# Leaving out the products on the identity whose results nothing reads

## The diff under test

All five groups of products on the identity that no result uses are left out, with the two helpers that issue them. Waits, order and everything else stay as they were.

```diff
-                def keep_warm(n, bank=WARM_BANK):
-                    for _ in range(n):
-                        nc.tensor.matmul(P[:, bank, 0:CH], IDN[:, :], IDN[:, :], start=True, stop=True)
-                def keep_warm_beside(n, bank):
-                    for _ in range(n):
-                        nc.tensor.matmul(P[:, bank, TOK:TOK + CH], IDN[:, :], IDN[:, :], start=False, stop=False,
-                                         skip_group_check=True)
 ...
                     if it == 0:
                         x_by_feature(it - 3)
-                        keep_warm(3, WARM_LATER)
                     if full_task(it):
                         scores(it)
 ...
                     if any_task(it):
                         key_values(it)
-                    if it == -1:
-                        keep_warm(4)
-                    if it == 0:
-                        keep_warm_beside(3, ATTN_BANK)
                     if any_task(it + 1):
                         logits(it + 1)
                     if it == -1:
                         pe.wait_ge(col_ready, 1)
-                        keep_warm(4, WARM_LATER)
 ...
                 pe.wait_ge(consts, IDENTITY)
-                keep_warm(WARM_UP)
                 for it in ITERATIONS:
                     layers(it)
```

More of the change, by code:

```diff
@@ L27 @@
 NW = 2 * QBLK
-WARM_UP = 10
 LN_EPS = 1e-5
@@ L66 @@
 START_BANK, TABLES_BANK = 2, 4
-WARM_BANK, WARM_LATER = 3, 4
 def full_task(t):
```

## What the kernel has to compute

```python
def reference(...):                      # x: 4 sequences x 1024 tokens x 128 features, f32
    x = L0_attn_x
    x = x + _layernorm(_L0_attn_ref(_layernorm(x), ...))   # six layers
    x = x + _layernorm(_L0_ffn_ref(_layernorm(x), ...))    # three blocks, each two linear maps with LoRA
    return x

# one of the six layers; 16 heads of 8 features, chunks of 128 tokens
q, k, v = (out @ W + b for W, b in ...)
Qp, Kp = (concat([exp(u - nrm), exp(-u - nrm)]) for ...)   # u = x @ omega, nrm = 0.5 * sum(x * x)
a   = causal linear attention(Qp, Kp, v)                   # scores within a chunk, a running state before it
h1  = _layer_norm(out + a @ Wo + bo)
out = _layer_norm(h1 + relu(h1 @ W1 + bf1) @ W2 + bf2)
```

## Where the time went without the edit

| what | before |
|---|---|
| median of 3 runs | 319.25 us (319.19 to 320.79) |
| the profiled execution | 319.46 us |
| its span, slowest core | 317.7 us |
| spans of the eight cores | 315.1 to 317.7 us |
| mean granted clock of TensorE | 0.992 to 0.999 |
| TensorE busy (matrix products) | 300.8 us, 95% |
| VectorE, ScalarE, GpSimd busy | 77%, 67%, 51% |
| chain that ended last | TensorE 85%, VectorE 6%, ScalarE 3% |
| chain up to 50 us | products of L510 (identity) 12.8% |

### Profiler output for the unedited kernel

The page is one execution under the profiler, slowest core; times in us unless marked ns, Lnnn a source line. Parts: engine busy times, 40 slices in busy tenths (PEclk is TensorE's granted clock), DMA queues, the critical chain, the costliest instruction groups (busy, mean ns, idle before and its releaser), DMA issues.

```text
span 317.7 us, 15331 instructions; the slowest of 8 cores (315.1 to 317.7 us)
## 1 busy us (share of the span) xinstructions
PE 300.8 (95%) x6483; PEld 257.9 (81%) x6483; DVE 243.2 (77%) x615; ACT 214.3 (67%) x463; POOL 163.1 (51%) x225
## 2 busy tenths in 40 slices
PE   7998999999999999999999999999999999799993
PEld 7876988888988888888888888888888777678882
DVE  4789688688788788788788778778898759837765
ACT  2566876876876877876877876787865776453440
POOL 3514556553756553756553765563855352034432
PEclk9999999999999999999999999999999999989999
DMA  7331011021001021011022011022000000000000
GB/s 116 122 101 66 11 52 38 2 71 61 12 22 37 3 70 64 8 53 38 2 70 67 5 54 38 2 70 70 3 2 5 2 2 3 4 2 0 0 2 33
DMA packets 4630, 10.99 MB, mean 35 GB/s; under 512 B 652, under 2 KB 2004, under 8 KB 4564
## 3 DMA queue, kind: packets, MB, share of 16 engines
q1 hardware_dynamic: 4032, 9.66, 9.6%
q10 hardware_dynamic: 532, 0.37, 1.1%
HBM read 9.76 MB, written 0.26 MB: 32 GB/s over the span
## 4 chain that ended last, share of the span: by engine, by line
PE 85%; DVE 6%; issue 4%; ACT 3%; POOL 1%; POOLq 0%; DVEq 0%; ACTq 0%
PE banks L707 13%; PE banks L534 8%; PE banks L624 7%; PE banks L687 7%; PE banks L632 7%; PE banks L555 6%; PE banks L641 6%; PE banks L571 5%; PE banks L601 4%; PE banks L659 4%; PE banks L588 4%; PE banks L694 3%; PE banks L650 3%; PE banks L510 2%; PE banks L606 2%
## 5 line engine op out<-in xcount | busy, mean ns | idle before, releaser
L1412 DVE TENSOR_TENSOR scores_masked<-banks,causal 128x1024 f32<-128x1024 f32 x44 | 53.7, 1224 | 6.8 <-PE banks L534 4.9
L707 PE MATMUL banks<-w_ffn,ff_feat 128*128 128x128 f32 x352 | 49.6, 286 | 0.7 <-ACT ff_feat L1165 0.7
L707 PEld LDWEIGHTS banks<-w_ffn,ff_feat 128*128 128x128 f32 x352 | 42.3, 191 | 8.7 <-issue 7.6
L1883 POOL TENSOR_TENSOR ln_rstd<-ln_var_eps,minus_half 128x2 f32<-128x2 f32 x22 | 16.9, 769 | 52.6 <-DVE ln_var_eps L1445 52.4
L1081 ACT ACTIVATE lines_squares<-banks,b_qk 128x256 f32<-128x256 f32 x92 | 36.3, 475 | 5.2 <-PE banks L606 4.8
L1165 ACT ACTIVATE ff_feat<-banks,tables_by_feature 128x256 f32<-128x256 f32 x88 | 36.7, 475 | 4.5 <-PE banks L694 3.7
L1887 POOL TENSOR_TENSOR ln_rstd<-ln_var_eps,minus_half 128x2 f32<-128x2 f32 x22 | 21.6, 982 | 34.0 <-DVE ln_var_eps L1456 33.9
L1103 ACT ACTIVATE phi_k<-banks 128x512 f32<-128x512 f32 x24 | 14.4, 598 | 25.7 <-PE banks L624 25.7
L534 PE MATMUL banks<-phi_q_by_parity,phi_k 32*64 32x128 f32 x1408 | 28.0, 279 | 1.0 <-issue 1.0
L1509 DVE TENSOR_TENSOR state<-state,kv_of_own_head 128x128 f32<-128x128 f32 x90 | 27.1, 301 | 2.2
L1095 ACT ACTIVATE phi_q_by_parity<-banks,other_head_bias 128x512 f32<-128x512 f32 x44 | 27.7, 686 | 0.0
(11 more groups left out here) (159 smaller groups left out, 771.2 us busy)
## 6 DMA issues: line engine op xcount, KB each, us to landing
w_ffn<-packed_w_ffn SPq DMA_DIRECT2D x6, 512.0 KB, 4.2
layer_rows<-packed_layer_rows SPq DMA_DIRECT2D x5, 512.0 KB, 3.7
w_attn<-packed_w_attn SPq DMA_DIRECT2D x5, 256.0 KB, 2.6
x_in_tok<-x SPq DMA_DIRECT2D x4, 128.0 KB, 6.2
q_int<-packed_q_int SPq DMA_DIRECT2D x1, 384.0 KB, 3.0
lora_a<-packed_lora_a SPq DMA_DIRECT2D x1, 384.0 KB, 3.3
q_bias_rows<-packed_q_bias SPq DMA_DIRECT2D x1, 384.0 KB, 3.4
layer_rows<-packed_layer_rows SPq DMA_DIRECT2D x1, 320.0 KB, 8.1
```

What stands on the lines that cost most here:

```text
L707: ins = nc.tensor.matmul(chunks("W2", t)[:, s, :], Y[:, t % 2, f, CH * s:CH * s + CH], WD[:, l, f, :], start=(first and s == 0 and f == ti ...
L1412: nc.vector.tensor_tensor(SM[:, 2 * pair:2 * pair + 2].rearrange("p g f s a i -> p (g f s a) i"), P[:, 2 * pair:2 * pair + 2, :].rearrange ...
```

## Measured

Change in run time: +1.4%.

| | before | products left out |
|---|---|---|
| median (lowest to highest), 4 runs each | 319.22 us (319.03 to 320.79) | 325.0 us (324.17 to 325.56) |
| ratio to before, 95% interval | | 1.0143 (1.0107 to 1.018) |
| profiled execution, its span | 319.46 us, 317.7 us | 325.56 us, 323.7 us |
| spans of the eight cores | 315.1 to 317.7 us | 318.8 to 323.7 us |

What follows compares the result with a forecast made beforehand. The prediction took a latency chain between TensorE and other engines to bound the start, with early delays reaching the end in full. It summed 319.25 - 2.4 saved + 4.1 lost to about 320.9 us, range 318.0 to 323.5 us.

Steps and rivals of the forecast that it cites:

- What bounds the start: Around the change: a latency chain in which TensorE and the other engines take turns sets the time.
- a delay there reaches the end one for one: Behind the start TensorE is busy almost throughout, so a delay of the early iterations was carried in full to the end.
- The low clock until about 17 us: Start of the kernel: without the first group, real work runs at 1.2 GHz, held there by holes; 4.1 us lost.
- The logits: Early logits (1.12 us) and scores (1.14 us): twice as long at the low clock, plus 2.3 us.
- The projections, values and transposes: Between logits and scores: about 3 us on the chain, doubling to show some 1.8 us, the rest under ScalarE's queries.
- 2.4 us saved by the array time that comes free: Start: real transposes 1.0 us earlier without the first ten products, plus time back in the holes; together 2.4 us saved.
- The 1.4 us put down for the holes: Gaps between early work: 0.5 us before the scores, about 0.6 us in iteration 0's group, perhaps 0.3 us in early holes.
- The way to the other side: Start: first projections raise the clock by about 9 us, only 1.0 us lost, kernel 317.8 us; no separate chance given.

## Afterwards

### Why the prediction fell short

The prediction said slower, 320.9 us with 318.0 to 323.5, for a loss of 1.7 us. The kernel took 325.0 us, a loss of 5.8 us against the four executions beside it, and of 4.3 us against the later ones of the kernel before. The direction was right; the time lies outside the range. **The measured outcome has two causes of about the same size: TensorE starts at its low clock, and its blocks of instructions, shifted by the 96 instructions that are gone, now arrive late behind loads of weights and other constants.** With as many instructions as before but next to no work in them the ratio to the kernel before fell from 1.0143 to 1.0073; what goes away there is the second cause, what stays is the first. Masked scores, from here on, are VectorE's masking of each task's scores, 42 groups in the trace; the third tells the early loss, and from the third to the 39th is the steady part.

- **What bounds the start, and that a delay there reaches the end one for one:** right. That the early delay isn't made good shows in the traces: core 7, 1.7 us late at its third masked scores, was 1.9 us late at its last ones, and no core made its early delay good.
- **The low clock until about 17 us, through holes that keep it low:** right. It lasted to about 18 us on core 0. The logits went from 1.12 to 2.09 us and the scores from 1.14 to 2.05 us, 1.9 us together where 2.3 was put. The projections, values and transposes were put at about 3 us, 1.8 us more at the low clock; on core 0 of the kernel before those ahead of the scores have 1.8 us on the chain (the 3 us come together only with those behind the scores), and they took 3.4 us, 1.6 us more.
- **2.4 us saved by the array time that comes free:** too much. The first transposes started 0.6 us earlier on core 0 (4.98 us instead of 5.54) and 1.1 us earlier on the core that the prediction read (4.98 instead of 6.05), but on core 0 the values behind them waited for their weights until 7.14 us. The 1.4 us put down for the holes did not show: with the clock still up and the fourteen products in the holes out, the third masked scores came at 22.4 to 22.6 us, against 22.0 to 23.1 us with them. TensorE then waits for ScalarE (1.31 us) and VectorE (0.71 us). Up to the third masked scores the loss was 2.3 us on the median core and 3.7 us on the slowest (0.7 us of it already a wait for instructions), where 1.7 was forecast.
- **The missing step: the sum ended where the products stood.** It had no term for the place of the instructions in the stream. From the third to the 39th masked scores the kernel needed 214.2 us instead of 212.4 on the median core, 4.2 us more on core 0, with waits of 1.46 and 1.75 us in the middle of 64 products that wait for nothing. With up to four products on the identity drawn together into a wider one, so that the clock was kept at the start and 60 instructions left out, the kernel was 1.27% slower; with all the products out and two loads of 512 KB moved by 4 us, the stretch fell to 211.9 us. The first of these shows that the low clock at the start isn't needed for that loss, the second that the loads are. The places agree: each of the 143 waits for instructions of 0.5 us or more, in eight kernels on eight cores, ends at the same place in a block of 256.
- **A fall of the clock in the middle, not foreseen either:** after the wait of 1.75 us core 0 ran at a granted clock of 0.54 to 0.61 from 134 to 138 us and lost 1.5 us against before. It got 1.6 us back at the end, where the kernel before had such a stretch.
- **The way to the other side** (the first projections raise the clock by 9 us, and the kernel ends at 317.8 us): it didn't happen on any of the eight cores; the earliest third masks were at 24.5 us.

The trace shows instructions arriving in packets of 16 KB, 52 of them with 0.85 MB. By the Trainium skill, "Runtime: NRT & Kernel Launch", section "Instruction fetch mechanics", each sequencer refills its buffer in blocks of 16 KiB over a DMA queue of its own, and the cost of crossing a block's end is "mostly hidden". The trace agrees on the size, and disagrees on the cost where a load is in flight: 1.46 and 1.75 us on core 0 of the changed kernel, up to 2.02 us on its core 6. The granted clock of the disturbed stretches goes down to 0.50 and no lower. By the Trainium skill, "TensorE: Matmul & The Clock Gate", Part 1, the gate has a half and a full level, and the number of slow products at the start varies from run to run; the traces agree on the levels, and the slow stretch varies between the cores of one execution: in the changed kernel a projection's product still has 410 ns at 18.1 us on core 2, and 280 ns at 16.8 us on core 3. With the 24 products back but only two columns wide, core 0 was slow until 24.6 us.

Open: why TensorE goes on only 0.9 to 1.6 us after the packet's end (1.2 us at 84.4 us, 1.4 in the median of the 143 waits), how far ahead a block is asked for, and whether it is the bytes of the load or its many small packets that hold the block back. None of this was tried. The 1.6 us that the changed kernel got back at the end rest on one profiled execution of each.

### What to carry to other kernels

Work that no result uses can have two functions: it can hold the array's clock through holes, and its instructions can keep the blocks of the stream clear of the loads. To price taking it out, cost the real work behind it at the low clock, and take as saved only what no other engine holds back. When a kernel of some thousand instructions changes far from the edit, look for an "issue" wait inside a run of products that wait for nothing, and for the packet of instructions and the load beside it (all waits of one cause end at the same place in a block of 256 instructions); to separate this from the edit's own effect, keep the number of instructions and take the work out of them.

### What the runs showed of the hardware

- A packet of 16 KB of instructions that met a load of 512 KB came 1.8 us later than with the load issued behind it (82.2 against 80.4 us, the scores beginning at 82.0 and 82.2 us), and cost TensorE 1.46 us. TensorE's waits for instructions end 0.9 to 1.6 us after their packet has ended. The phase of the stream against the loads is worth 0.7 to 1.3% of this kernel: 56 or 60 instructions fewer cost as much as 96 fewer.
- The full clock, reached behind the ten products ahead, was lost again at about 10 to 12 us on nine cores and kept on five, of two kernels with the same first instructions; all fourteen had the same holes of 1.3 and 0.8 us with real work between them. With the fourteen products in the holes the third masked scores came at 22.0 to 23.1 us on all eight, at no cost that shows.
- One wait of 1.75 us with TensorE empty, in a stretch otherwise busy all the time, was followed by 4 us at a granted clock of 0.54 to 0.61 on core 0, and by no fall on core 4. The granted clock reads 1.00 in the first 18 us of the changed kernel, where products have 410 instead of 280 ns: a cold start has to be read from durations.
